# Strassen inside Strassen on one core: left parts, sums and the next input load are queued at other places around the output chunks

## The chip, the cores and the metric

The kernel runs on one NeuronCore of a Trainium2 chip. Five engines work on their own instruction queues, strictly in order, and wait for each other by semaphores: TensorE (PE in the profile, with PEld for its weight loads), VectorE (DVE), ScalarE (ACT), GpSimd (POOL) and SyncE (SP), which here only issues DMA transfers. The metric is the device time of one execution in microseconds (us). Matmuls write to PSUM; DVE and ACT read PSUM, POOL does not touch it here.

## The reference

For each of 128 batches b, x is a 128 x 1024 float32 matrix (channels by time). Two residual layers follow each other:

```
x = x + einsum('bct,bcd->bdt', x, weights[cond[b]])                 # 128x128 weight per batch
x = x + x @ W.T + scaling * (x @ A[adapter[b]].T) @ B[adapter[b]].T # W is 1024x1024, rank 16
```

The kernel uses that both layers are linear: it forms z = x (I + W^T) + low rank first, and then the output as (I + weight)^T z. Its precision is float32, made from a high and a low part of each operand: a product is three matmuls, high by high, low by high and high by low.

## The kernel before, in words

Batches are taken in pairs (64 pairs). A pair's two 128 x 1024 inputs and the 1024 x 1024 matrix are cut into halves of 512, and the two-by-two block product is done by Winograd's form of Strassen with seven products: product s is a left matrix (A11, or a sum S1, S2, S3, S4 of blocks, or A22) times a right matrix that stays in SBUF all the time. Product 3 (called P4 in the title; its left blocks are A12 and the like of *quarters*) is itself done by Strassen over blocks of 256 columns: seven small products in two groups, `group_1` and `group_2`, with their own left parts A12_, S1_, S2_, S4_, S3_, A22_ (`y_high`, `y_low`), their own sums on POOL (`y_sums_1`, `y_sums_2`) and their own combination on DVE (`add_p1_p6`, `add_p6`, `add_p1_p7`). The small products of an even and of an odd pair differ in where their right matrices lie (argument g, 0 or 1), and both take their blocks from two inputs in `x_raw`, one buffer per slot: an even pair uses slot 1, an odd pair slot 0.

For each product the left matrix's high part is made by ACT (`x_high`, line 838), its low part by DVE (`x_low`, line 1204): raw minus high. S1 to S4 are sums that POOL makes from the raw blocks (`left_sums_1`, `left_sums_2`).

A pair's z has four chunks of 128 x 512: Z11, Z22, Z12, Z21, finished in that order. A chunk goes through a chain of four: DVE adds the last accumulator to a held part (`z_sum`, line 1306), ACT casts the sum to the high part (`z_high`, line 909), DVE subtracts to get the low part (`z_low`, line 1313; for Z21 `z21_high` and `z21_low`, lines 895 and 1269), and PE multiplies by the batch's weight, three matmuls (`final`, lines 498 to 500). Then ACT or DVE copies the result out of PSUM (`out_copy`) and SP stores it.

PE's order in a loop round (an even pair, then an odd pair) is: product 0 with the last pair's Z12 chunk after its second of four steps; in an even pair the adapter products of the two pairs to come (`xa_product`, 64 short matmuls, line 483); `group_1`; product 1 (in an even pair with Z21's chunk in it); product 2; `group_2`; a low-rank matmul; product 4 (in an odd pair with Z21's chunk and two low-rank matmuls in it); product 5 with this pair's Z11 chunk after its second step; low-rank matmuls; the Z22 chunk. The left parts of the *next* pair's products 2, 0 and 1 are made at the end of the current pair, among the z chunks.

Every engine's order is written out by hand in `even_pair`, `odd_pair` (a Fori loop of 29 rounds, i = 2 to 30) and once more for the last two pairs. Pairs 1 to 3 have an order of their own. SP's order is in `step`: slot 1 is the step of an even pair, slot 0 that of an odd one. A step first reads indices out of SBUF (`picks`), then stores Z22 and Z12 of the pair before, Z21, and loads weights (`load_wc`) and the low-rank factors (`load_b`, eight transfers of 128 KB, into `b_sel`) for the next pair. Both input loads `load_x` of a round, 1 MB each, are issued in the odd pair's step.

Of the kernel before, what the change touches and what calls it, by code (L numbers as in the profile page):

```python
# [17 lines left out]
def bass_cond_then_lora(nc: bass.Bass, x_t, cond, adapter, cond_w, w_t, a_t, b_t, scalings, out):  # L18
# [52 lines left out]
    def at_pair(p):  # L71
        return 6 * p - 6 if first_pairs(p) else 5 * p - 2
# [21 lines left out]
    with ExitStack() as ctx:  # L94
# [200 lines left out]
        def _(sp):  # L295
# [80 lines left out]
            def step(p, i, slot, loads_x=True, loads=True):  # L376
# [7 lines left out]
                row, before, before1 = held(2 * p), held(2 * p - 2), held(2 * p - 1)  # L384
                if loads_x and slot == 0 and not first:
                    sums_made, a12_split = held(at_four(i, 1) + 4), held(at_y(i, 1) + A12_)
                    a22_split, parts_made = held(at_y(i, 1) + A22_), held(at_pair(p + 1))
                sp.wait_ge(out_diag_ready, 2 * p)
                store(before1, Z22)
                if loads_x and slot == 1 and first:  # L390

                    sp.wait_ge(y_lo_ready, at_y(2, 0))
                    sp.wait_ge(xa_done, p + 1)
                    load_x(p + 2, 1)
                elif loads_x and slot == 0 and not first:

                    sp.wait_ge(y_sum_ready, sums_made)
                    sp.wait_ge(y_lo_ready, a12_split)
                    load_x(p + 1, 1)

# [13 lines left out]
                if loads:  # L414
                    sp.wait_ge(wc_lo_ready, p + 1)
                    load_wc(conds)
                    sp.wait_ge(lr12_done, p + 1)
                    load_b(adapters, 0)
                    sp.wait_ge(lr1_done, p + 1)
                    load_b(adapters, 1)  # L420
                sp.wait_ge(out_diag_ready, 2 * p + 1)
                store(row, Z11)

# [34 lines left out]
        def _(pe):  # L458
# [224 lines left out]
            def even_pair(p, i, first=False):  # L683

                pe.wait_ge(z_lo_ready, 4 * p - 4)
                product(0, p, 1, lambda: final_z12(p))

# [68 lines left out]
            def odd_pair(p, i):  # L756
                pe.wait_ge(z_lo_ready, 4 * p - 4)
                product(0, p, 0, lambda: final_z12(p))

# [52 lines left out]
        def _(act):  # L812
# [284 lines left out]
            def even_pair(p, i):  # L1097
# [17 lines left out]
                x_high(2, p + 1, 0, i + 1)  # L1115
                x_high(0, p + 1, 0, i + 1)
                z_high(p, Z11, bank)
                keep_p4(i, 0)
                y_high(A12_, i, 1)
                y_high(S1_, i, 1)  # L1120
                z_high(p, Z22, bank)
                y_high(S2_, i, 1)
                x_high(1, p + 1, 0, i + 1)
                z_high(p, Z12, bank)
                out_copy(p, Z11)

            def odd_pair(p, i, last=False):
# [20 lines left out]
                z_high(p, Z22, bank)  # L1148
                out_copy(p, Z11)
                if not last:  # L1150
                    x_high(1, p + 1, 1, i + 1)
                z_high(p, Z12, bank)

# [20 lines left out]
        def _(dve):  # L1174
# [325 lines left out]
            def even_pair(p, i):  # L1500
# [16 lines left out]
                x_low(2, p + 1, 0)  # L1517
                x_low(0, p + 1, 0)
                z_sum(p, Z11, bank, i=i)
                z_low(p, Z11, bank)  # L1520
                add_p1_p7(i, 0)
                y_low(A12_, i, 1)
                z_sum(p, Z22, bank)
                y_low(S1_, i, 1)
                z_low(p, Z22, bank)
                y_low(S2_, i, 1)
                x_low(1, p + 1, 0)
                z_sum(p, Z12, bank)
                z_low(p, Z12, bank)

            def odd_pair(p, i, last=False):
                bank = a_ps[1]
                x_low(4, p, 0)
                sum_m1(p, i)
                out_copy(p - 1, Z12)
                xa_low(p, 1)
                y_low(S4_, i, 1)
                y_low(S3_, i, 1)
                y_low(A22_, i, 1)
                add_p1_p6(i, 1)  # L1540
                add_p6(i, 1)
                x_low(5, p, 0)
                sum_z21_even(p, i)
                if not last:
                    x_low(2, p + 1, 1)
                z21_low(p - 1, z21_a)
                add_p1_p7(i, 1)
                wc_low(p)
                z_sum(p, Z11, bank)
                if not last:  # L1550
                    x_low(0, p + 1, 1)
                z_low(p, Z11, bank)
                out_copy(p - 1, Z21)
                z_sum(p, Z22, bank)
                z_low(p, Z22, bank)
                if not last:
                    x_low(1, p + 1, 1)
                z_sum(p, Z12, bank)
                z_low(p, Z12, bank)

# [21 lines left out]
        def _(pool):  # L1582
# [91 lines left out]
            def even_pair(p, i):  # L1674
                y_sums_1(i, 0)
                left_sums_1(p + 1, 0, i)
                y_sums_2(i, 0)
                left_sums_2(p + 1, 0)
                wc_low(p)
                y_sums_1(i, 1)  # L1680
                wc_eye(p + 1)

            def odd_pair(p, i, last=False):

                y_sums_2(i, 1)
                if not last:
                    left_sums_1(p + 1, 1, i)
                    left_sums_2(p + 1, 1)
                    wc_eye(p + 1)

# [5 lines left out]
            even_pair(NP - 2, NP // 2 - 1)  # L1696
            odd_pair(NP - 1, NP // 2 - 1, last=True)

# [32 lines left out]
```

## Time and profile before

| what | us |
|---|---|
| median of 3 runs (1910.22 to 1914.92) | 1913.44 |
| the profiled execution | 1927.18 |
| its span, first to last instruction | 1925.0 |
| mean granted TensorE clock | 0.937 of full |
| busy: PE / DVE / ACT / POOL | 1665.2 / 1121.0 / 758.9 / 651.6 |

The profile is of one execution. Its instants are microseconds from the span's start. A row of the timeline gives start, duration, engine, line, operation and, in brackets, how long the engine stood idle before it and what released it. PE's busy time counts pipelined matmuls with modelled ends, so it says little on how close PE is to its best; the waits do. 1.00 is the higher clock level (2.4 GHz), 0.50 the lower (1.2 GHz); a number between them is a mean over the stretch.

### The profile page before, as it was taken

What the parts mean: (1) busy time and instruction counts of PE and PEld (TensorE: products, weight loads), DVE (VectorE), ACT (ScalarE), POOL (GpSimd) and SP (SyncE); (2) the same over time, 40 slices, a digit from 0 to 9 for tenths busy, and PEclk for the clock granted to TensorE, in tenths of its full rate; (3) what the DMA queues carried; (4) which work ended last, traced back from release to release, by engine and by line L of the source; (5) the groups of instructions that cost most, each with busy time, mean ns of one, the idle gap of its engine ahead of it and who ended that gap; (6) DMA issues with size and microseconds to landing.
All of it is one profiled execution on the core that took longest, in us unless ns stands there. A gap on an engine that the chain in (4) does not pass through costs nothing.

```text
span 1925.0 us, 34748 instructions
## 1 busy us (share of the span) xinstructions
PE 1665.2 (87%) x9592; PEld 1349.6 (70%) x9592; DVE 1121.0 (58%) x1817; ACT 758.9 (39%) x1609; POOL 651.6 (34%) x658
## 2 busy tenths in 40 slices
PE   9988888888888888888889888898888888898888
PEld 7776676766767667766667676776767766676766
DVE  8865555555555655556555555555555555555555
ACT  6543343333433434333344343343333333343343
POOL 1333233432334324343243432334323343233431
PEclk9999898989989999899999999999989998899999
DMA  7524342343423434234342344333433234343342
GB/s 264 151 95 139 117 131 82 120 139 104 137 88 120 139 110 136 84 120 139 118 130 82 120 141 124 122 88 114 144 120 123 82 120 139 101 134 94 120 139 74
DMA packets 119526, 233.05 MB, mean 121 GB/s; under 512 B 17875, under 2 KB 50901, under 8 KB 119509
## 3 DMA queue, kind: packets, MB, share of 16 engines
q1 hardware_dynamic: 118596, 231.15, 39.0%
q10 hardware_dynamic: 912, 1.70, 0.3%
q8 instruction: 7, 0.11, 0.0%
q14 instruction: 11, 0.08, 0.0%
HBM read 164.10 MB, written 68.68 MB: 121 GB/s over the span
## 4 chain that ended last, share of the span: by engine, by line
PE 49%; DVE 12%; SPq 9%; issue 9%; DMA 9%; ACT 7%; POOL 4%; DVEq 1%; POOLq 0%; ACTq 0%
PE a_ps L463 15%; PE b_ps L463 10%; DMA x_raw<-x_t_dram 8%; PE d_ps L474 5%; SPq L301 4%; ACT x_hi L838 4%; PE out_ps L498 4%; PE c_ps L474 4%; DVE z_parts L1313 4%; SPq L320 3%; PE xa_ps L483 3%; DVE z_parts L1269 3%; ACT z_parts L909 2%; PE out_ps L500 2%; PE out_ps L499 2%
## 5 line engine op out<-in xcount | busy, mean ns | idle before, releaser
L463 PE MATMUL a_ps<-w_parts,x_hi 128*128 128x512 f32 x1536 | 496.5, 406 | 0.2 <-ACT m L925 0.2
L1204 DVE TENSOR_TENSOR x_lo<-x_sum,x_hi 128x512 fp32r<-128x512 f32 x252 | 208.6, 828 | 322.8 <-ACT x_hi L838 322.7
L463 PEld LDWEIGHTS a_ps<-w_parts,x_hi 128*128 128x128 f32 x1536 | 302.9, 197 | 67.8 <-ACT m L925 0.6
L498 PE MATMUL out_ps<-z_parts,wc_hi 128*128 128x512 f32 x255 | 131.2, 515 | 252.3 <-DVE z_parts L1313 145.1
L463 PE MATMUL b_ps<-w_parts,x_hi 128*128 128x512 f32 x1008 | 335.7, 416 | 0.0
L463 PE MATMUL a_ps<-w_parts,x_lo 128*128 128x512 f32 x768 | 309.3, 403 | 0.0
L498 PEld LDWEIGHTS out_ps<-z_parts,wc_hi 128*128 128x128 f32 x255 | 52.4, 205 | 338.3 <-DVE z_parts L1313 209.5
L463 PEld LDWEIGHTS b_ps<-w_parts,x_hi 128*128 128x128 f32 x1008 | 200.0, 203 | 42.8 <-issue 0.2
L1595 POOL TENSOR_TENSOR x_sum<-x_raw 128x512 f32<-128x512 f32 x61 | 90.6, 1485 | 401.9 <-DMA x_raw<-x_t_dram 393.9
L838 ACT CAST x_hi<-x_sum 128x512 fp32r<-128x512 f32 x252 | 156.6, 622 | 128.0 <-PE a_ps L463 57.4
L463 PE MATMUL b_ps<-w_parts,x_lo 128*128 128x512 f32 x504 | 207.0, 411 | 0.0
L1638 POOL TENSOR_TENSOR wc_raw<-wc_raw,ident 128x128 f32<-128x128 f32 x124 | 55.9, 471 | 414.7 <-DMA wc_raw<-cond_w_dram 414.7
L463 PEld LDWEIGHTS a_ps<-w_parts,x_lo 128*128 128x128 f32 x768 | 151.0, 197 | 34.6
L909 ACT CAST z_parts<-m 128x512 fp32r<-128x512 f32 x128 | 79.2, 619 | 212.1 <-DVE m L1306 212.1
L1210 DVE TENSOR_TENSOR x_lo<-y_sum,x_hi 128x256 fp32r<-128x256 f32 x244 | 118.5, 515 | 70.3 <-ACT x_hi L850 66.4
L1204 DVE TENSOR_TENSOR x_lo<-x_raw,x_hi 128x512 fp32r<-128x512 f32 x67 | 47.9, 715 | 174.7 <-ACT x_hi L838 174.7
L1632 POOL TENSOR_TENSOR y_sum<-x_raw,y_sum 128x256 f32<-128x256 f32 x61 | 60.2, 987 | 256.4 <-DVE x_lo L1210 256.4
L850 ACT CAST x_hi<-y_sum 128x256 fp32r<-128x256 f32 x244 | 92.8, 404 | 127.9 <-PE d_ps L474 125.4
L1608 POOL TENSOR_TENSOR x_sum<-x_raw,x_sum 128x512 f32<-128x512 f32 x61 | 90.9, 1490 | 142.8 <-DVE x_lo L1204 142.8
L474 PE MATMUL c_ps<-w_parts,x_hi 128*128 128x256 f32 x732 | 136.6, 283 | 1.8 <-DVE x_lo L1210 1.8
L1313 DVE TENSOR_TENSOR z_parts<-m,z_parts 128x512 fp32r<-128x512 f32 x128 | 88.6, 692 | 61.2 <-ACT z_parts L909 61.0
L474 PEld LDWEIGHTS c_ps<-w_parts,x_hi 128*128 128x128 f32 x732 | 117.8, 191 | 7.1 <-DVE x_lo L1210 2.5
(166 smaller groups left out, 3187.9 us busy)
## 6 DMA issues: line engine op xcount, KB each, us to landing
b_sel<-b_scratch SPq DMA_DIRECT2D x508, 128.0 KB, 2.8
x_raw<-x_t_dram SPq DMA_DIRECT2D x63, 1024.0 KB, 5.6
out_dram<-out_a SPq DMA_DIRECT2D x128, 256.0 KB, 2.7
out_dram<-out_b SPq DMA_DIRECT2D x127, 256.0 KB, 2.0
a_sel<-a_t_dram SPq DMA_DIRECT2D x128, 128.0 KB, 4.9
wc_raw<-cond_w_dram SPq DMA_DIRECT2D x128, 64.0 KB, 2.0
arena<-w_t_dram SPq DMA_DIRECT2D x4, 512.0 KB, 7.0
x_raw<-x_t_dram SPq DMA_DIRECT2D x4, 256.0 KB, 5.8
```

Source lines behind the costliest of these rows:

```text
L301: return [sp.value_load(idx[0:1, bass.ds(2 * p + j, 1)], min_val=0, max_val=n - 1) for j in range(2)]
L463: mm = nc.tensor.matmul(bank[:, :], lhs[home[s]][:, t], w_parts[s][:, v, k, :], start=OPENS[s] and k == 0 and v == 0 and lhs is x_hi, stop ...
L474: mm = nc.tensor.matmul(bank[:, half * QUARTER:(half + 1) * QUARTER], lhs[:, t], right[v][:, k, :], start=opens and k == 0 and v == 0 and ...
L498: nc.tensor.matmul(o, wc_hi[:, j, :], zh, start=True, stop=False)
L838: nc.scalar.copy(x_hi[home(p)[s]][:, :], left(s, slot)).then_inc(y_hi_ready if s == 3 else x_hi_ready, 1)
L850: nc.scalar.copy(y_parts(n)[0], y_raw(n, g)).then_inc(y_hi_ready, 1)
L909: nc.scalar.copy(z_parts[c % 2][:, 0, :], src[:, :]).then_inc(z_hi_ready, 1)
L1204: nc.vector.tensor_tensor(x_lo[place][:, :], left(s, slot), x_hi[place][:, :].bitcast(F32), ALU.subtract).then_inc(y_lo_ready if s == 3 el ...
L1210: nc.vector.tensor_tensor(lo, y_raw(n, g), hi.bitcast(F32), ALU.subtract).then_inc(y_lo_ready, 1)
L1313: nc.vector.tensor_tensor(z_parts[c % 2][:, 1, :], src[:, :], z_parts[c % 2][:, 0, :].bitcast(F32), ALU.subtract).then_inc(z_lo_ready, 1)
L1595: nc.gpsimd.tensor_tensor(s1, a21, a22, ALU.add).then_inc(sum_ready, 1)
L1608: nc.gpsimd.tensor_tensor(s4, a12, s2, ALU.subtract).then_inc(sum_ready, 1)
```

## The change

Nothing is computed differently; instructions stand at other places in their engines' queues.

- **PE**: in the loop's pairs the Z12 chunk of the pair before stands behind product 0 instead of in its middle.
- **ACT and DVE, even pair**: the next pair's left part 0 (A11) moves from ahead of Z11's chain to behind Z22's sum; left part 1 (S1) moves behind Z12's chain; the three left parts A12_, S1_, S2_ of the odd pair's small products stand together ahead of Z22's sum. ACT copies Z11's output out before it casts Z12.
- **ACT and DVE, odd pair**: left part 2 (S2) moves on DVE from ahead of Z21's low part to behind it and behind `add_p1_p7`; left part 0 moves on DVE behind Z22's sum; left part 1 moves behind Z12's chain.
- **POOL**: `y_sums_2` of the odd pair's small products moves from the odd pair's start into the even pair, ahead of `wc_eye`.
- **SP**: the slot 1 input load moves from the odd pair's step into the even pair's step, behind the weight load; the store of Z11 follows it, and the eight `load_b` transfers come after both.

```diff
 # sync: step
-                elif loads_x and slot == 0 and not first:
-                    sp.wait_ge(y_sum_ready, sums_made)
-                    sp.wait_ge(y_lo_ready, a12_split)
-                    load_x(p + 1, 1)
...
                     load_wc(conds)
+                if loads_x and slot == 1 and not first:
+                    sp.wait_ge(y_sum_ready, sums_made)
+                    sp.wait_ge(y_lo_ready, a12_split)
+                    load_x(p + 2, 1)
+                if slot == 1 and not first:
+                    sp.wait_ge(out_diag_ready, 2 * p + 1)
+                    store(row, Z11)
+                if loads:
                     sp.wait_ge(lr12_done, p + 1)
                     load_b(adapters, 0)
                     sp.wait_ge(lr1_done, p + 1)
                     load_b(adapters, 1)
 # tensor: even_pair (not the first), and the same with slot 0 in odd_pair
-                product(0, p, 1, lambda: final_z12(p))
+                    product(0, p, 1)
+                    final_z12(p)
 # scalar: even_pair
                 x_high(2, p + 1, 0, i + 1)
-                x_high(0, p + 1, 0, i + 1)
                 z_high(p, Z11, bank)
                 keep_p4(i, 0)
                 y_high(A12_, i, 1)
                 y_high(S1_, i, 1)
+                y_high(S2_, i, 1)
+                x_high(0, p + 1, 0, i + 1)
                 z_high(p, Z22, bank)
-                y_high(S2_, i, 1)
+                out_copy(p, Z11)
+                z_high(p, Z12, bank)
                 x_high(1, p + 1, 0, i + 1)
-                z_high(p, Z12, bank)
-                out_copy(p, Z11)
 # scalar: odd_pair, its end
                 out_copy(p, Z11)
+                z_high(p, Z12, bank)
                 if not last:
                     x_high(1, p + 1, 1, i + 1)
-                z_high(p, Z12, bank)
 # gpsimd: even_pair
                 y_sums_1(i, 1)
+                y_sums_2(i, 1)
                 wc_eye(p + 1)
 # gpsimd: odd_pair
-                y_sums_2(i, 1)
```

The order of VectorE shows the rest. At the end of an even pair (here the copy behind the loop; x_lo3 and x_lo4 are the low parts for the small products, x_lo2, x_lo0 and x_lo1 the next pair's left parts 2, 0 and 1, m1 and m5 the sums of Z11 and Z22), before:

```order
L1204 TENSOR_TENSOR x_lo2<-x_sum1,x_hi2 128x512
L1204 TENSOR_TENSOR x_lo0<-x_raw0,x_hi0 128x512
L1306 TENSOR_TENSOR m1<-c_ps,m1 128x512
L1313 TENSOR_TENSOR z_parts0<-m1,z_parts0 128x512
L1242 TENSOR_TENSOR p2_b<-d_ps,p2_b 128x512
L1210 TENSOR_TENSOR x_lo3<-x_raw1,x_hi3 128x512
L1306 TENSOR_TENSOR m5<-a_ps0,m5 128x512
L1210 TENSOR_TENSOR x_lo4<-y_sum,x_hi4 128x256
L1313 TENSOR_TENSOR z_parts1<-m5,z_parts1 128x512
```

and now:

```order
L1216 TENSOR_TENSOR x_lo2<-x_sum1,x_hi2 128x512
L1318 TENSOR_TENSOR m1<-c_ps,m1 128x512
L1325 TENSOR_TENSOR z_parts0<-m1,z_parts0 128x512
L1254 TENSOR_TENSOR p2_b<-d_ps,p2_b 128x512
L1222 TENSOR_TENSOR x_lo3<-x_raw1,x_hi3 128x512
L1222 TENSOR_TENSOR x_lo4<-y_sum,x_hi4 128x256 x2
L1318 TENSOR_TENSOR m5<-a_ps0,m5 128x512
L1216 TENSOR_TENSOR x_lo0<-x_raw0,x_hi0 128x512
L1325 TENSOR_TENSOR z_parts1<-m5,z_parts1 128x512
```

Z11's sum (into m1) no longer stands behind x_lo0, and both halves of x_lo4 stand ahead of Z22's sum (into m5).

In the middle of an odd pair, still on VectorE (out_b holds Z21, c_ps the accumulator of the third small product; x_lo2 is the left part for the pair after), before:

```order
L1256 TENSOR_TENSOR out_b<-c_ps,out_b 128x512
L1203 ISA
L1204 TENSOR_TENSOR x_lo2<-x_sum1,x_hi2 128x512
L1267 REGISTER_ALU
L1268 REGISTER_ALU
L1269 TENSOR_TENSOR z_parts1<-out_b,z_parts1 128x512
```

and now:

```order
L1268 TENSOR_TENSOR out_b<-c_ps,out_b 128x512
L1279 REGISTER_ALU
L1280 REGISTER_ALU
L1281 TENSOR_TENSOR z_parts1<-out_b,z_parts1 128x512
L1251 REGISTER_ALU
L1252 REGISTER_ALU
L1254 TENSOR_TENSOR p2_b<-d_ps,p2_b 128x512
L1215 ISA
L1216 TENSOR_TENSOR x_lo2<-x_sum1,x_hi2 128x512
```

Z21's low part (into z_parts1) went ahead of x_lo2.

On SyncE, from the weight load of an even pair's step on (x_raw1 is slot 1's input, out_a holds Z11 and Z22), before:

```order
L308 DMA wc_raw<-cond_w_dram 128x128
L320 ISA
L320 DMA b_sel0<-b_scratch 32x1024 x4
L320 ISA
L320 DMA b_sel1<-b_scratch 32x1024 x4
L421 REGISTER_ALU
L327 ISA
L327 DMA out_dram<-out_a 128x512
```

and now:

```order
L308 DMA wc_raw<-cond_w_dram 128x128
L416 ISA
L417 ISA
L297 ISA
L297 DMA x_raw1<-x_t_dram 128x2x1024
L420 REGISTER_ALU
L327 ISA
L327 DMA out_dram<-out_a 128x512
L320 ISA
L320 DMA b_sel0<-b_scratch 32x1024 x4
L320 ISA
L320 DMA b_sel1<-b_scratch 32x1024 x4
```

The input load and the store of Z11 stand ahead of the low-rank factors' transfers; before, the load came in the next step, behind that step's index reads and its first store.

## Rows read from the trace of the kernel before

**Rows 1.** The page, busy time of each engine:

```profile
PE 1665.2 (87%) x9592; PEld 1349.6 (70%) x9592; DVE 1121.0 (58%) x1817; ACT 758.9 (39%) x1609; POOL 651.6 (34%) x658
```

**Rows 2.** Waits: who waited for whom, us, times, longest:

```profile
PE out_ps L498 <- DVE z_parts L1313: 145.1, 131, 4.3
PE out_ps L498 <- DVE z_parts L1269: 104.3, 29, 4.7
```

**Rows 3.** Stretches of PE: from:to, length, busy (matmuls), clock, DMA:

```profile
40.00:60.00 20.00, 19.94 (x88) 1.00 0.56 175
906.08:923.81 17.73, 17.73 (x154) 1.00 0.15 55
926.12:930.17 4.05, 4.05 (x12) 0.62 0.00 0
951.31:954.45 3.14, 3.14 (x7) 0.50 0.00 0
1870.45:1925.00 54.55, 46.55 (x295) 0.99 0.23 76
```

**Rows 4.** Timeline of PE, adapter products: first, two in mid-run, last of 30:

```profile
121.16 1.95 PE L483 MATMUL xa_ps<-x_raw,a_sel 128*32 128x128 f32 x64
...
906.08 1.96 PE L483 MATMUL xa_ps<-x_raw,a_sel 128*32 128x128 f32 x64
...
965.90 1.96 PE L483 MATMUL xa_ps<-x_raw,a_sel 128*32 128x128 f32 x64
...
1870.45 1.95 PE L483 MATMUL xa_ps<-x_raw,a_sel 128*32 128x128 f32 x64
```

**Rows 5.** Timeline of an even pair's end, DVE, ACT and PE, around Z11:

```profile
918.43 1.28 DVE L1204 TENSOR_TENSOR x_lo<-x_sum,x_hi 128x512 fp32r<-128x512 f32 x1 [2.03 <-ACT x_hi L838]
...
922.64 0.62 ACT L838 CAST x_hi<-x_raw 128x512 fp32r<-128x512 f32 x1 [4.25 <-PE a_ps L463]
...
923.91 0.68 DVE L1306 TENSOR_TENSOR m<-c_ps,m 128x512 f32<-128x512 f32 x1
925.38 0.69 DVE L1313 TENSOR_TENSOR z_parts<-m,z_parts 128x512 fp32r<-128x512 f32 x1 [0.78 <-ACT z_parts L909]
...
926.12 0.50 PE L498 MATMUL out_ps<-z_parts,wc_hi 128*128 128x512 f32 x1 [2.15 <-DVE z_parts L1313]
```

**Rows 6.** Timeline of the odd pair behind it, five engines, around Z21:

```profile
939.45 0.41 SPq L297 DMA_DIRECT2D x_raw<-x_t_dram  x1
...
945.16 1.30 POOL L1595 TENSOR_TENSOR x_sum<-x_raw 128x512 f32<-128x512 f32 x1 [13.54 <-DMA x_raw<-x_t_dram]
...
947.85 0.62 ACT L838 CAST x_hi<-x_sum 128x512 fp32r<-128x512 f32 x1 [1.39 <-POOL x_sum L1597]
...
949.51 1.74 DVE L1269 TENSOR_TENSOR z_parts<-out_b,z_parts 128x512 fp32r<-128x512 f32 x1
...
951.31 0.80 PE L498 MATMUL out_ps<-z_parts,wc_hi 128*128 128x512 f32 x1 [3.65 <-DVE z_parts L1269]
```

**Rows 7.** Timeline of PE: Z12 and Z22 chunks of that odd pair, and of the last:

```profile
933.22 0.50 PE L498 MATMUL out_ps<-z_parts,wc_hi 128*128 128x512 f32 x1 [0.66 <-DVE z_parts L1313]
...
960.24 0.50 PE L498 MATMUL out_ps<-z_parts,wc_hi 128*128 128x512 f32 x1
...
1896.49 0.50 PE L498 MATMUL out_ps<-z_parts,wc_hi 128*128 128x512 f32 x1 [0.59 <-DVE z_parts L1313]
...
1917.18 0.50 PE L498 MATMUL out_ps<-z_parts,wc_hi 128*128 128x512 f32 x1
```

**Rows 8.** Timeline, that round: POOL's small sums, SP's factor loads, their first use:

```profile
919.25 1.07 POOL L1625 TENSOR_TENSOR y_sum<-y_sum,x_raw 128x256 f32<-128x256 f32 x1
...
929.75 0.73 POOL L1632 TENSOR_TENSOR y_sum<-x_raw,y_sum 128x256 f32<-128x256 f32 x1 [7.80 <-DVE x_lo L1210]
...
930.11 3.63 SPq L320 DMA_DIRECT2D b_sel<-b_scratch  x8
...
945.88 0.40 PE L490 MATMUL a_ps<-b_sel,xa_t 128*128 128x512 f32 x1
```

More of the change, by code:

```diff
@@ L384, in step @@
                 row, before, before1 = held(2 * p), held(2 * p - 2), held(2 * p - 1)
-                if loads_x and slot == 0 and not first:
-                    sums_made, a12_split = held(at_four(i, 1) + 4), held(at_y(i, 1) + A12_)
-                    a22_split, parts_made = held(at_y(i, 1) + A22_), held(at_pair(p + 1))
+                if loads_x and not first:
+                    if slot == 1:
+                        sums_made, a12_split = held(at_four(i, 1) + 4), held(at_y(i, 1) + A12_)
+                    else:
+                        a22_split, parts_made = held(at_y(i, 1) + A22_), held(at_pair(p + 1))
                 sp.wait_ge(out_diag_ready, 2 * p)
@@ L420, in step @@
                     load_b(adapters, 1)
-                sp.wait_ge(out_diag_ready, 2 * p + 1)
-                store(row, Z11)
+                if slot == 0 or first:
+                    sp.wait_ge(out_diag_ready, 2 * p + 1)
+                    store(row, Z11)
             conds, adapters = picks(1)
@@ L685, in even_pair @@
                 pe.wait_ge(z_lo_ready, 4 * p - 4)
-                product(0, p, 1, lambda: final_z12(p))
+                if first:
+                    product(0, p, 1, lambda: final_z12(p))
+                else:
+                    product(0, p, 1)
+                    final_z12(p)
                 pe.wait_ge(xa_lo_ready, 2 * p)
@@ L757, in odd_pair @@
                 pe.wait_ge(z_lo_ready, 4 * p - 4)
-                product(0, p, 0, lambda: final_z12(p))
+                product(0, p, 0)
+                final_z12(p)
                 pe.wait_ge(z_sum_ready, 3 * p)
@@ L1517, in even_pair @@
                 x_low(2, p + 1, 0)
-                x_low(0, p + 1, 0)
                 z_sum(p, Z11, bank, i=i)
@@ L1522, in even_pair @@
                 y_low(A12_, i, 1)
+                y_low(S1_, i, 1)
+                y_low(S2_, i, 1)
                 z_sum(p, Z22, bank)
-                y_low(S1_, i, 1)
+                x_low(0, p + 1, 0)
                 z_low(p, Z22, bank)
-                y_low(S2_, i, 1)
-                x_low(1, p + 1, 0)
                 z_sum(p, Z12, bank)
                 z_low(p, Z12, bank)
+                x_low(1, p + 1, 0)
             def odd_pair(p, i, last=False):
@@ L1543, in odd_pair @@
                 sum_z21_even(p, i)
+                z21_low(p - 1, z21_a)
+                add_p1_p7(i, 1)
                 if not last:
                     x_low(2, p + 1, 1)
-                z21_low(p - 1, z21_a)
-                add_p1_p7(i, 1)
                 wc_low(p)
                 z_sum(p, Z11, bank)
-                if not last:
-                    x_low(0, p + 1, 1)
                 z_low(p, Z11, bank)
@@ L1554, in odd_pair @@
                 z_sum(p, Z22, bank)
+                if not last:
+                    x_low(0, p + 1, 1)
                 z_low(p, Z22, bank)
+                z_sum(p, Z12, bank)
+                z_low(p, Z12, bank)
                 if not last:
                     x_low(1, p + 1, 1)
-                z_sum(p, Z12, bank)
-                z_low(p, Z12, bank)
             pair_2(2, 1)
@@ L1680, in even_pair, with odd_pair @@
                 y_sums_1(i, 1)
+                y_sums_2(i, 1)
                 wc_eye(p + 1)
-            def odd_pair(p, i, last=False):
-                y_sums_2(i, 1)
[L1686 to L1689, printed above, removed]
+            def odd_pair(p, i):
+                left_sums_1(p + 1, 1, i)
+                left_sums_2(p + 1, 1)
+                wc_eye(p + 1)
             pair_2(2, 1)
@@ L1696, in _ @@
             even_pair(NP - 2, NP // 2 - 1)
-            odd_pair(NP - 1, NP // 2 - 1, last=True)
 _INS = ["x_t", "cond", "adapter", "cond_w", "w_t", "a_t", "b_t", "scalings"]
```

## The prediction

> **What bounds the kernel now.** I read the page's busy times first. PE is busy 87% of the span and the next engine, DVE, 58% [rows 1], so PE is the candidate, and the question is what the other 13% and PE's slow stretches are. The view of waits answers the first half. Nearly all of PE's idle time ends on the first matmul of a final chunk (line 498), released by the low part of Z11, Z22 or Z12 (145.1 us, 131 times) or by that of Z21 (104.3 us, 29 times) [rows 2]: 249.4 us in all. No input load, product or small product appears there. A single chunk is late because something else stands ahead of it in the queue of DVE or ACT, which the timeline shows at two places.
>
> *Even pair, Z11.* DVE has finished the left part before at 918.43 + 1.28 = 919.7. Z11's accumulator is long complete, but the next row in DVE's queue is left part 0 of the next pair, and ACT's cast for it waits 4.25 us until product 4 has freed its buffer, at 922.64. Z11's sum therefore starts at 923.91, its low part at 925.38, and PE, due at 923.81 by the end of its dense stretch [rows 3], starts at 926.12 after 2.15 us idle [rows 5].
>
> *Odd pair, Z21.* PE idles 3.65 us. Z21's low part starts at 949.51, behind left part 2 of the next pair. That one needs the sum S2, cast by ACT at 947.85, made by POOL from 945.16 on out of an input that SP requested at 939.45 [rows 6]. A load request that is late by SP's order holds up an output chunk that has nothing to do with it.
>
> The second half is the clock. Behind the two long waits PE's granted clock is 0.62 over 4.05 us (12 matmuls) and 0.50 over 3.14 us (7 matmuls) [rows 3]: the lower level, 1.2 GHz, for a good part of the first stretch and the whole of the second. At the higher level a 512-column matmul costs 20.00/88 = 0.227 us (40 to 60 us, clock 1.00) [rows 3], so the 19 matmuls lost 7.19 - 4.31 = 2.9 us. The dense stretches of [rows 3] with no long wait ahead of them have clock 1.00, the longest over 20 us.
>
> **The round without waits.** One round (adapter products to adapter products) lasts 965.90 - 906.08 = 59.82; the mean of 29 rounds is (1870.45 - 121.16)/29 = 60.32 [rows 4]. What PE alone needs can be put together from rows of this trace:
>
> - adapter products to the place of Z11's chunk: 17.73, dense, clock 1.00 [rows 3];
> - from there to the Z12 slot: Z11 (3 matmuls), half of product 5 (6), two low-rank, Z22 (3), half of product 0 (6): 20 x 0.227 = 4.54;
> - from Z12 to Z22 of the odd pair: 27.02 in the round shown, but 1917.18 - 1896.49 = 20.69 in the last pair, 63 [rows 7]. That pair has no next pair, so no left part 2, 0 or 1 and no input load stands among its chunks. It is what the odd pair costs once they are out of the way, and it is measured, not modelled;
> - Z22, product 0, Z12: 18 x 0.227 = 4.09.
>
> Together 47.05 us, 12.8 less than the round shown. Where Z12 stands inside or behind product 0 does not alter this sum.
>
> **The change part by part.** *Left part 0 behind Z22's sum (even pair).* Z11's sum can start at 919.7. From sum to PE the chain takes 926.12 - 923.91 = 2.21 [rows 5], so Z11 is ready at 921.9, 1.9 us before it is due: the 2.15 us and the slow stretch behind go. What is late next? DVE now does Z11's low part (921.2, chain 1.47 after the sum), `add_p1_p7`, A12_, S1_, S2_ and then Z22's sum. At 0.69 each, as the row of 925.38 has it, Z22's sum starts by 924.6, product 4 being done at 922.64, and the chunk is ready by 926.8. PE is due there 11 matmuls behind 923.81, at 926.3. So Z22 may be 0.5 late at worst, 0 if the half-size S1_ and S2_ take less than a full-size op.
>
> *Z12 behind product 0, its chain ahead of left part 1.* Due at 926.3 + 15 x 0.227 = 929.7. Its sum starts when product 5 is done (about 925.9) and DVE is through Z22's low part (926.8), so it is ready by 929.0. The 0.66 of [rows 7] goes, with 0.7 to spare. Left part 1 now ends some 0.7 later, and PE needs it only after `group_1`.
>
> *POOL's sums and the input load (SP).* S2_'s low part is done by 924.6, POOL's two sums, each 0.73 to 1.07 [rows 8], by 926.7. They started at 929.75 before. SP then requests the slot 1 input at 926.8, not 939.45: it passes the index reads, two stores and eight factor loads. With 5.71 from request to POOL (939.45 to 945.16) and 2.69 to S2 (to 947.85) [rows 6] the sum is there at 935.2. In the round shown the low-rank matmul ahead of product 4 comes 945.88 - 933.22 = 12.66 behind Z12 [rows 7, 8]; in the new round, with the Z12 slot at 906.08 + 22.27 = 928.35, that is 941.0. Left part 2 is needed by nobody before that: 5.8 us of cover.
>
> *Factor loads behind the load.* This is the cost side. Before, they were requested from 930.11 on and first used at 945.88 [rows 8]. Now SP waits for POOL, requests the input, stores Z11 and requests the factors from 927.6 to 931.2 (3.63 for eight). Served strictly in order at the rate of the input, 5.7 us per MB, they land at 926.8 + 5.7 x 2.25 = 939.6, against a use at 941.0. Hidden, with 1.4 to spare; without that cover every missing microsecond is one of PE's.
>
> *Left part 2 behind Z21's low part (odd pair).* Takes the 3.65 and the 0.50 stretch away even if the input came late: the last pair, with nothing ahead of Z21, is the measure.
>
> *POOL beside DVE.* POOL's four sums of the next input move from beside Z21 to beside the low parts S4_, S3_ and A22_ of the odd pair, and its small sums to beside Z22's chain. In this trace a DVE low part that ran beside POOL took 1.74 instead of 0.69 [rows 5, 6], 1.05 more. S4_ to A22_ have several us of cover before `group_2`, Z22 has none. The Trainium skill ("SBUF — State Buffer", section "Who interferes with whom") says that a DVE instruction with two SBUF inputs and a GpSimd instruction that reads SBUF exclude each other for a whole instruction, whoever comes first. By that rule Z22 could lose a full POOL sum in every round, and by the row the loss is 1.05: a round of 48.9 and some 1582 us. The 1.74 agrees with the rule, but not every meeting of the two shows it.
>
> *What is left over.* The lower bound is 0 (47.05). The upper is four chunks late by the 0.66 of [rows 7] each, 2.6. I take 0.75, nearer to the lower end, since in the last pair Z22 and Z21 came with next to no wait: 47.8 us.
>
> **The sum.** Up to the first adapter product of the loop nothing moves: 121.16. 29 rounds x 47.8 = 1386.2. The rest of the trace, 54.55 [rows 3], loses the even pair's 2.15 and 0.66: 51.7. Span 1559.1. The profiled execution lasts 1927.18 with a span of 1925.0, so 2.2 lie around it: 1561.3. The median of the runs is 1913.44/1927.18 = 0.9929 of the profiled one: 1550 us. One microsecond per round is 29 us.
>
> **The rivals.** *A, the factors come late.* If transfers run slower than 5.7 us per MB beside the stores, PE waits at the low-rank matmul of the odd pair. For it: only 1.4 us of cover by the in-order reckoning. Against it: that reckoning takes the slowest service. Price 1 to 4, say 2.5 us per round: 1622.
>
> *B, the wait changes its place to a left part.* Left part 0 now stands behind A12_, S1_, S2_ on ACT, and S2_ needs POOL's sum that ended at 919.25 + 1.07 = 920.3 [rows 8]. ACT comes to S2_ after Z11's cast (920.4 plus 0.62) and A12_'s, so not before 921.6: 1.3 of cover. If POOL falls 3 us back in the shorter round, ACT stands 1.7, and Z22 and product 0 of the odd pair wait: 1.7 to 2 plus some slow clock: 1610.
>
> *C, the load does not come earlier.* If SP is held at another wait and the input lands when it did, Z21 is still free, but the low part S2 blocks Z11's sum of the odd pair. Then only the even pair's 2.15, 0.66 and 1.3 of clock, and part of Z21's 3.65, are won: a round of 52 to 54, 1675 to 1730.
>
> *D, slower.* SP stands at POOL's sums with the factor loads and Z11's store behind it, in order. This decides the sign if the factors land over 12.8 us behind their use, at 953.8, so a request of the input at 941.0 or later. POOL's sums would have to end 14 us later than worked out; even in the order of before they ended by 931.8. If they ended at 944, the round would be 3 us longer than before, 2000 us.
>
> **Chances.** Forecast as worked out (rounds of 47 to 49.7, 1529 to 1605): 0.68. A 0.11, B 0.10, C 0.07, D 0.02, no change at all 0.02. The range of 8 in 10 runs from 1520, below the floor by the spread of single runs, to 1640, which takes in A and B. Faster by over 0.3%, about what a measurement of this kernel can tell from no change, holds for everything but D and nothing: 0.96; same 0.02; slower 0.02.
>
> **What would show it.** Right: PE's waits on the first matmul of a final chunk under 60 us in all; a round of 47 to 49; clock 1.00 almost throughout; the slot 1 input requested some 20 us into the round (before 33); POOL waiting for DVE or the low part instead of 13.5 us for the input. Wrong: PE waiting for a DMA into b_sel (A), ACT idle ahead of S2_ (B), the request still behind the factor loads (C), or a clock that falls although PE never waits, which no row here shows.

## The result and the profile after

The changed kernel takes 1544.81 us (median of 4 runs, 1543.62 to 1545.47); the kernel before took 1914.18 us beside it (4 runs, 1910.22 to 1916.56). The ratio is 0.8071, 95% interval 0.8057 to 0.8086. The forecast was 1550 us, with a range from 1520 to 1640. The profiled execution of the changed kernel took 1544.78 us, with a span of 1542.9.

The page of the changed kernel: the busy times and the granted clock in forty slices (9 stands for 90% or more).

```profile
PE 1525.9 (99%) x9592; PEld 1289.8 (84%) x9592; DVE 1149.3 (74%) x1817; ACT 755.2 (49%) x1609; POOL 679.7 (44%) x658
PEclk9999999999999999999999999999999999999999
```

PE does the same 9592 matmuls as in [rows 1] and is now busy 99% of the span. Its busy time has fallen by 139 us too, without one matmul less: a matmul at the lower clock, and the first one after a wait, count as longer busy (0.80 for the first one behind Z21's wait in [rows 6], 0.39 for the same one below). The mean granted clock is 0.998, where it was 0.937. DVE's busy time rose by 28 us and POOL's by the same: more of their instructions run beside each other and are stretched, like the rows of 1.14 and 1.74 below, and PE does not wait for them.

Two rows of the waits of the changed kernel (who waited for whom: us in all, times, longest), POOL's for the input and the only one of PE on a final chunk's low part:

```profile
POOL x_sum L1607 <- DMA x_raw<-x_t_dram: 118.0, 26, 4.7
PE out_ps L505 <- DVE z_parts L1325: 6.5, 5, 4.2
```

The two rows of PE in [rows 2], 249.4 us, have shrunk to 6.5 us in all, and 4.18 of that is in pair 3, ahead of the rounds. Within the 29 rounds the view lists no wait of PE at all. PE's rows at the rounds' beginnings, the first, two in mid-run and the last of 30, answer to [rows 4]:

```profile
119.75 1.95 PE L490 MATMUL xa_ps<-x_raw,a_sel 128*32 128x128 f32 x64
...
735.07 1.96 PE L490 MATMUL xa_ps<-x_raw,a_sel 128*32 128x128 f32 x64
...
782.38 1.95 PE L490 MATMUL xa_ps<-x_raw,a_sel 128*32 128x128 f32 x64
...
1492.32 1.95 PE L490 MATMUL xa_ps<-x_raw,a_sel 128*32 128x128 f32 x64
```

The mean round is (1492.32 - 119.75)/29 = 47.33 us, where it was 60.32; every round lies between 47.29 and 47.49. One window over the round shown (length, PE busy and matmuls, then PEld, DVE, ACT, POOL, the clock, DMA) has PE busy for all but 0.11 us, at the higher clock:

```profile
735.07:782.38 47.31, 47.20 (x302) 40.04 (x301) 34.69 (x57) 23.09 (x50) 21.84 (x22) 1.00 0.49 150
```

The even pair's end, DVE and PE, around Z11 and Z22, answers to [rows 5]:

```profile
747.41 0.95 DVE L1216 TENSOR_TENSOR x_lo<-x_sum,x_hi 128x512 fp32r<-128x512 f32 x1 [1.66 <-ACT x_hi L850]
748.28 0.68 DVE L1318 TENSOR_TENSOR m<-c_ps,m 128x512 f32<-128x512 f32 x1
749.75 0.69 DVE L1325 TENSOR_TENSOR z_parts<-m,z_parts 128x512 fp32r<-128x512 f32 x1 [0.78 <-ACT z_parts L921]
...
752.23 0.68 DVE L1318 TENSOR_TENSOR m<-a_ps,m 128x512 f32<-128x512 f32 x1
752.83 0.85 DVE L1216 TENSOR_TENSOR x_lo<-x_raw,x_hi 128x512 fp32r<-128x512 f32 x1
753.69 1.14 DVE L1325 TENSOR_TENSOR z_parts<-m,z_parts 128x512 fp32r<-128x512 f32 x1
...
752.78 0.39 PE L505 MATMUL out_ps<-z_parts,wc_hi 128*128 128x512 f32 x1
755.28 0.39 PE L505 MATMUL out_ps<-z_parts,wc_hi 128*128 128x512 f32 x1
```

Z11's sum follows left part 2 at once, its low part is done at 750.44, and PE takes it at 752.78: 2.3 us of cover where there were 2.15 of wait. Left part 0 now stands between Z22's sum and low part. That low part is stretched to 1.14 beside POOL, ends at 754.83, and still has 0.45 of cover.

The odd pair behind it, SP, POOL, DVE and PE, answers to [rows 6] and [rows 8]:

```profile
754.54 0.38 SPq L297 DMA_DIRECT2D x_raw<-x_t_dram  x1
755.72 4.13 SPq L320 DMA_DIRECT2D b_sel<-b_scratch  x8
...
760.01 1.44 POOL L1607 TENSOR_TENSOR x_sum<-x_raw 128x512 f32<-128x512 f32 x1 [4.45 <-DMA x_raw<-x_t_dram]
...
770.17 0.69 DVE L1281 TENSOR_TENSOR z_parts<-out_b,z_parts 128x512 fp32r<-128x512 f32 x1 [0.77 <-ACT z_parts L907]
771.38 0.68 DVE L1216 TENSOR_TENSOR x_lo<-x_sum,x_hi 128x512 fp32r<-128x512 f32 x1
...
769.85 0.40 PE L497 MATMUL a_ps<-b_sel,xa_t 128*128 128x512 f32 x1
771.47 0.39 PE L505 MATMUL out_ps<-z_parts,wc_hi 128*128 128x512 f32 x1
775.39 0.50 PE L505 MATMUL out_ps<-z_parts,wc_hi 128*128 128x512 f32 x1
```

The input is requested 19.5 us into the round instead of 33.4, POOL waits 4.45 for it instead of 13.54, Z21's low part waits only for its own cast, and neither Z21 (771.47) nor Z11 (775.39) shows a wait. Z11 has next to nothing to spare, though: its low part ends at 775.34, and its first matmul takes 0.50 and not 0.39.

### The profile page after: what moved, and what is told of

Same layout as the page of the kernel before. It is cut to its first block, busy times and chain, and to the rows that moved or that the text cites. A ratio compares the mean times of both kernels' runs of the same rounds, so it can differ in the third digit from the quotient of the medians.

```text
span 1542.9 us, 34777 instructions
## 1 busy us (share of the span) xinstructions
PE 1525.9 (99%) x9592; PEld 1289.8 (84%) x9592; DVE 1149.3 (74%) x1817; ACT 755.2 (49%) x1609; POOL 679.7 (44%) x658
## 4 chain that ended last, share of the span: by engine, by line
PE 85%; DVE 8%; ACT 4%; issue 3%; DVEq 0%; ACTq 0%; POOL 0%; POOLq 0%
PE a_ps L470 30%; PE b_ps L470 16%; PE d_ps L481 12%; PE c_ps L481 8%; PE xa_ps L490 4%; PE out_ps L505 4%; PE out_ps L507 3%; PE out_ps L506 3%; DVE m L1318 3%; ACT z_parts L921 3%; DVE z_parts L1325 2%; PE a_ps L497 1%; DVE out_b L1376 1%; ACT wc_hi L960 1%; PE a_ps L512 1%
## 5 line engine op out<-in xcount | busy, mean ns | idle before, releaser
L470 PE MATMUL a_ps<-w_parts,x_hi 128*128 128x512 f32 x1536 | 474.9, 390 | 0.2 <-ACT m L937 0.2
L470 PE MATMUL b_ps<-w_parts,x_hi 128*128 128x512 f32 x1008 | 313.1, 392 | 0.0
L1216 DVE TENSOR_TENSOR x_lo<-x_sum,x_hi 128x512 fp32r<-128x512 f32 x252 | 190.7, 757 | 97.3 <-ACT x_hi L850 97.1
L1650 POOL TENSOR_TENSOR wc_raw<-wc_raw,ident 128x128 f32<-128x128 f32 x124 | 84.0, 698 | 371.9 <-DMA wc_raw<-cond_w_dram 371.9
L1222 DVE TENSOR_TENSOR x_lo<-y_sum,x_hi 128x256 fp32r<-128x256 f32 x244 | 184.2, 787 | 65.9 <-ACT x_hi L862 65.0
L470 PEld LDWEIGHTS b_ps<-w_parts,x_hi 128*128 128x128 f32 x1008 | 185.8, 189 | 36.2 <-issue 0.2
L1325 DVE TENSOR_TENSOR z_parts<-m,z_parts 128x512 fp32r<-128x512 f32 x128 | 103.9, 812 | 53.9 <-ACT z_parts L921 53.4
L505 PE MATMUL out_ps<-z_parts,wc_hi 128*128 128x512 f32 x255 | 106.7, 418 | 9.7 <-DVE z_parts L1325 6.5
L470 PEld LDWEIGHTS b_ps<-w_parts,x_lo 128*128 128x128 f32 x504 | 94.9, 188 | 20.5
L481 PE MATMUL c_ps<-w_parts,x_lo 128*128 128x256 f32 x366 | 103.6, 283 | 0.0
L506 PE MATMUL out_ps<-z_parts,wc_hi 128*128 128x512 f32 x255 | 99.9, 392 | 0.0
```

The costliest lines, as they stand in the source:

```text
L470: mm = nc.tensor.matmul(bank[:, :], lhs[home[s]][:, t], w_parts[s][:, v, k, :], start=OPENS[s] and k == 0 and v == 0 and lhs is x_hi, stop ...
L481: mm = nc.tensor.matmul(bank[:, half * QUARTER:(half + 1) * QUARTER], lhs[:, t], right[v][:, k, :], start=opens and k == 0 and v == 0 and ...
L505: nc.tensor.matmul(o, wc_hi[:, j, :], zh, start=True, stop=False)
L506: nc.tensor.matmul(o, wc_hi[:, j, :], zl, start=False, stop=False)
L1216: nc.vector.tensor_tensor(x_lo[place][:, :], left(s, slot), x_hi[place][:, :].bitcast(F32), ALU.subtract).then_inc(y_lo_ready if s == 3 el ...
L1222: nc.vector.tensor_tensor(lo, y_raw(n, g), hi.bitcast(F32), ALU.subtract).then_inc(y_lo_ready, 1)
```

## The experiments

Each kernel is the changed kernel with one part undone, one cost added or, in the last case, one more part done, or the kernel before with one part done. Where two theories are named, the first is the expectations' queue theory and the second their load theory. A round is the distance from adapter product to adapter product. The ratios are to the kernel before as it ran beside them: 1913.33 us for the two swaps and the two of the load, 1907.67 for left part 0 done alone, 1909.98 for the other four.

**The input load back in the odd step.** All else stays as in the changed kernel.

```diff
                 elif loads_x and slot == 0 and not first:
+                    sp.wait_ge(y_sum_ready, sums_made)
+                    sp.wait_ge(y_lo_ready, a12_split)
+                    load_x(p + 1, 1)
...
-                if loads_x and slot == 1 and not first:
-                    ...
-                    load_x(p + 2, 1)
```

> The changed kernel, with the slot 1 input load alone put back into the odd pair's step. Queue theory (a chunk waits for what stands ahead of it in its engine's queue, and only for that): Z21 stays free, since S2 stands behind it, but S2's low part now comes about 38.6 us into the round and blocks Z11's sum of the odd pair, which is some 1.2 to 2 us late: 1590 us, 1575 to 1610. Load theory (the gain of the odd pair is the earlier input): PE waits there by several us with slow clock behind it, 1650 or more. If the load's place were of no matter: 1545.

1660.86 us (1657.59 to 1660.99), ratio 0.8678, 0.8659 to 0.8698; the mean round is 51.33, 4.00 longer. POOL, DVE and PE in the odd pair of the round that begins at 735.16, and the clock behind (one window: length, PE, PEld, DVE, ACT, POOL, clock, DMA):

```profile
769.93 1.29 POOL L1605 TENSOR_TENSOR x_sum<-x_raw 128x512 f32<-128x512 f32 x1 [13.95 <-DMA x_raw<-x_t_dram]
...
773.61 1.11 DVE L1214 TENSOR_TENSOR x_lo<-x_sum,x_hi 128x512 fp32r<-128x512 f32 x1 [1.24 <-ACT x_hi L848]
774.65 1.50 DVE L1368 TENSOR_TENSOR wc_lo<-wc_raw,wc_hi 128x256 fp32r<-128x256 f32 x1
...
771.83 0.50 PE L503 MATMUL out_ps<-z_parts,wc_hi 128*128 128x512 f32 x1
...
778.28 0.50 PE L503 MATMUL out_ps<-z_parts,wc_hi 128*128 128x512 f32 x1 [2.30 <-DVE z_parts L1323]
```

```profile
777.90:780.30 2.40, 2.02 (x6) 1.59 (x7) 2.22 (x5) 0.87 (x3) 0.00 (x0) 0.67 0.18 69
```

Each theory got half. Z21 is free although the input lands as late as before (771.83, no wait), so its wait was one of DVE's order, as the first theory said. But the late left part 2 now stands ahead of Z11's chain, which comes 2.30 late. The first theory had counted on this and put its price far too low: the row after left part 2, which runs beside POOL, takes 1.50 instead of 0.42, and the clock falls behind the wait, to 0.67 in this window. As a mechanism this is rival C of the prediction, whose round of 52 to 54 came out at 51.3.

**The swap on DVE alone, in the kernel before.**

```diff
-                if not last:
-                    x_low(2, p + 1, 1)
                 z21_low(p - 1, z21_a)
+                if not last:
+                    x_low(2, p + 1, 1)
```

> The kernel before, with one edit: in the odd pair left part 2 stands behind Z21's low part and add_p1_p7 on VectorE. Queue theory: Z21's wait of 3.65 us and the 1.5 us lost to the slow clock behind it go, Z11 of the odd pair waits some 1.9 us instead of 0.7 since S2 and left part 0 still stand ahead of it: a round of 55.9, 1800 us (1780 to 1830). Load theory: the input comes as late as ever, so about 1914 or a few us under it.

1865.42 us (1853.95 to 1870.98), ratio 0.9740, 0.9696 to 0.9784: 1.7 us a round and not 4, so the first theory's 1800 was missed too. Its waits:

```profile
PE out_ps L498 <- DVE z_parts L1313: 225.8, 127, 4.2
PE out_ps L498 <- DVE z_parts L1269: 2.2, 8, 0.3
```

Z21's 104.3 us of [rows 2] are gone, and 80.7 of them have come back on the other row: Z11 of the odd pair waits 2.1 to 3.3 in every round. Without the earlier load the swap hands most of the wait to the next chunk.

**The swap undone in the changed kernel**, left part 2 ahead of Z21's low part again (the reverse of the diff above).

> The changed kernel, with left part 2 put back ahead of Z21's low part on VectorE in the odd pair (the input still comes early). Queue theory: S2 is there in time, but ACT casts it behind Z21's high part, so Z21's low part ends 1.2 us later than now, 0.5 to 0.9 us beyond PE's due time: 1570 us (1555 to 1580). Load theory: 1545, no change.

1574.44 us (1573.67 to 1575.44), ratio 0.8232, 0.8216 to 0.8249, as expected. Z21's chunk waits the same in every round:

```profile
784.26 0.39 PE L470 MATMUL a_ps<-w_parts,x_lo 128*128 128x512 f32 x1
785.35 0.50 PE L505 MATMUL out_ps<-z_parts,wc_hi 128*128 128x512 f32 x1 [0.70 <-DVE z_parts L1281]
785.69 0.39 PE L506 MATMUL out_ps<-z_parts,wc_hi 128*128 128x512 f32 x1
```

The round is 48.31, so a wait that the trace shows as 0.70 costs 0.98. The further 0.28, called a restart here, lies on both sides of the wait. The trace counts a wait from the modelled end of the matmul before (784.26 and 0.39 more), but in a dense stream the next one would have started 0.227 after 784.26: 0.16. And the second matmul starts 0.34 after the first (785.35 to 785.69) instead of 0.227: 0.11.

**The earlier load alone, in the kernel before**, with POOL's `y_sums_2` and the order of SP's stores that go with it, and nothing of PE, ACT and DVE.

```diff
+                if loads_x and slot == 1 and not first:
+                    sp.wait_ge(y_sum_ready, sums_made)
+                    sp.wait_ge(y_lo_ready, a12_split)
+                    load_x(p + 2, 1)
...
                 y_sums_1(i, 1)
+                y_sums_2(i, 1)
                 wc_eye(p + 1)
...
-                y_sums_2(i, 1)
```

> The kernel before, with the input load and POOL's small sums of the change alone (SP asks for slot 1 in the even pair's step). Load theory and queue theory agree that Z21's wait shrinks, and differ in what is left: queue theory says Z21 still waits 1.1 us behind S2's low part and Z11 of the odd pair 1.2, no slow clock behind Z21, a round of 56.2, 1810 us (1785 to 1840); load theory says that the odd pair is then as good as in the changed kernel, some 1730.

1789.58 us (1787.62 to 1794.20), ratio 0.9365, 0.9342 to 0.9387: 4.3 us a round, within the first theory's range and far from the second's 1730. Z21 still waits 0.70 and Z11 of the odd pair 0.90 to 0.93; the even pair's 2.16 is untouched. Rounds of 55.0, 55.7 and 56.3 follow each other, and what differs first is the clock behind the same 2.16, and after it the waits of the next chunks (three successive rounds, windows as above):

```profile
695.90:698.90 3.00, 2.79 (x11) 1.98 (x11) 2.56 (x5) 1.44 (x4) 0.00 (x0) 1.00 0.00 0
750.92:753.92 3.00, 3.00 (x10) 2.46 (x11) 2.56 (x5) 1.14 (x3) 0.00 (x0) 0.75 0.00 0
806.65:809.65 3.00, 3.00 (x8) 2.40 (x9) 2.56 (x5) 1.14 (x3) 0.00 (x0) 0.56 0.00 0
```

**Left part 0 ahead of Z11's chain again, in the changed kernel's even pair.**

```diff
 # scalar                                  # and x_low(0, p + 1, 0) the same way on vector
+                x_high(0, p + 1, 0, i + 1)
                 z_high(p, Z11, bank)
...
                 y_high(S2_, i, 1)
-                x_high(0, p + 1, 0, i + 1)
```

> The changed kernel, with left part 0 of the even pair (its cast and its low part) put back ahead of Z11's chain. Queue theory: Z11's sum waits for product 4 again, PE stands 2.15 us, A12_, S1_ and S2_ come later too and with them Z22 by up to 1 us, and where the clock falls behind such a wait 1.3 us more: 1640 to 1680, 1660. If the clock does not fall: 1607 to 1635. If Z11 was no cause: 1545.

1662.82 us (1661.10 to 1664.81), ratio 0.8708, 0.8684 to 0.8732. The time is the expected one, but is made up otherwise. The waits and the clock behind the first, in one round of 51.2 (3.9 more):

```profile
753.67 0.50 PE L505 MATMUL out_ps<-z_parts,wc_hi 128*128 128x512 f32 x1 [2.15 <-DVE z_parts L1325]
757.61 0.50 PE L505 MATMUL out_ps<-z_parts,wc_hi 128*128 128x512 f32 x1 [0.96 <-DVE z_parts L1325]
```

```profile
753.67:756.67 3.00, 2.98 (x11) 1.99 (x11) 2.42 (x5) 1.07 (x4) 1.10 (x2) 1.00 0.00 0
```

The 2.15 of [rows 5] is back to the hundredth, but its clock loss is not, in any round. The expectation had counted 1.3 for it; in its place stand two restarts of 0.28 and the whole of Z22's wait, for which up to 1 us was expected: 2.15 + 0.96 + 0.56 make 3.67 of the 3.9.

**Left part 0 behind Z22's sum, in the kernel before**, the same step done alone.

```diff
 # vector                                  # and x_high(0, p + 1, 0, i + 1) the same way on scalar
                 x_low(2, p + 1, 0)
-                x_low(0, p + 1, 0)
                 z_sum(p, Z11, bank, i=i)
...
                 z_sum(p, Z22, bank)
+                x_low(0, p + 1, 0)
```

> The kernel before, with left part 0 of the even pair behind Z22's sum on ACT and DVE and nothing else changed. If each chunk's wait is a cost of its own, the 2.15 us at Z11 go, with the 0.28 us that a restart of PE costs (0.98 a round for a wait of 0.70 in the kernel with the odd swap undone), and in those rounds in which the clock fell behind it another 1 us or so: 2.4 to 3.4 a round, 70 to 100 us, some 1825 us. Z21's wait stays near 3.6. If the waits are handed on (the load's request and POOL's sums keep their own pace, so that Z21 becomes later by what Z11 wins), Z21's wait grows to 5 or more and the gain is under 40 us: over 1875 us.

1800.43 us (1795.40 to 1804.10), ratio 0.9442, 0.9418 to 0.9466: 3.7 us a round, a little over the upper figure of the expectation. Z21's wait did not grow:

```profile
PE out_ps L498 <- DVE z_parts L1269: 98.4, 29, 4.2
```

Some of the wait was handed on all the same, to a chunk that the expectation does not name: Z12 of the even pair now waits 1.31 to 1.53 in every round, 1.40 in the mean, where it waited 0.87. In the profiled executions the round is 55.97, 4.35 shorter. PE's waits in the rounds are 187.3 us instead of 239.7, which is 1.81 of that a round; 114 restarts instead of 152 are 0.37. The rest, 2.2, is left over, and the clock did change: behind Z21's 3.65 it was 0.50 [rows 3], and here it differs from round to round.

```profile
334.57 0.50 PE L498 MATMUL out_ps<-z_parts,wc_hi 128*128 128x512 f32 x1 [3.44 <-DVE z_parts L1269]
...
389.57 0.50 PE L498 MATMUL out_ps<-z_parts,wc_hi 128*128 128x512 f32 x1 [3.27 <-DVE z_parts L1269]
```

```profile
334.57:337.57 3.00, 3.00 (x13) 2.50 (x14) 1.58 (x3) 0.85 (x2) 0.00 (x0) 1.00 0.00 0
389.57:392.57 3.00, 3.00 (x10) 2.40 (x11) 1.58 (x3) 0.85 (x2) 0.00 (x0) 0.72 0.00 0
```

**Z12's chunk in the middle of product 0 again, in the changed kernel.**

```diff
-                    product(0, p, 1)
-                    final_z12(p)
+                product(0, p, 1, lambda: final_z12(p))
...
```

> The changed kernel, with Z12's chunk put back into the middle of product 0 in the loop. Queue theory: Z12's low part is ready 0.1 us after that place in one pair and 0.3 in the other, so 0.4 us per round: 1556 (1548 to 1565). Rival: the waits of 0.66 and 1.0 us of before come back in full, 1595. If Z12's place is of no matter: 1545.

1557.25 us (1556.60 to 1559.09), ratio 0.8153, 0.8135 to 0.8172; 0.43 us a round, as expected. The view of waits shows none of it (PE waits 6.6 us for Z's low parts, against 6.5): delays this short escape it.

**The factor loads later in the changed kernel**, by eight more index reads on SP ahead of them.

```diff
+                if slot == 1 and not first and loads_x:
+                    for _ in range(4):
+                        pick(cond_sb, n_cond, p)
                 if loads:
                     sp.wait_ge(lr12_done, p + 1)
                     load_b(adapters, 0)
```

> The changed kernel, with eight more index reads (results unused) on SP ahead of the factor loads in the even pair's step, about 5.7 us. In-order reckoning of the prediction (1.4 us of cover): the factors land 4.3 us late, 1670. By the landings in the trace of the changed kernel (requests end at 759.85, 4.0 us to landing, used at 769.85: 6 us of cover): 1545 to 1555.

1544.74 us (1544.62 to 1545.04), ratio 0.8087, 0.8065 to 0.8108: no change against 1544.81. In the round that begins at 735.04 SP's rows are

```profile
754.51 0.38 SPq L297 DMA_DIRECT2D x_raw<-x_t_dram  x1
755.15 0.35 SPq L327 DMA_DIRECT2D out_dram<-out_a  x1
760.72 3.64 SPq L320 DMA_DIRECT2D b_sel<-b_scratch  x8
```

so the requests go out 5.0 us later than in the changed kernel (755.72), and PE still waits for none of them. The prediction's reckoning had left 1.4. How late they land is told with rival A below.

**An attempt at more: pair 3.** The one long wait left in the changed kernel is Z11's in pair 3, behind the quarter sums of the right matrix that DVE makes once.

```diff
 # vector, pair 3
+                n4_quarters_1()
...
+                n4_quarters_2()
-                dve.wait_ge(m1_ready, p + 1)
-                nc.vector.memset(p2_b[:, :], 0.0).then_inc(p2_cleared, 1)
-                n4_quarters()
...
+                dve.wait_ge(m1_ready, p + 1)
+                nc.vector.memset(p2_b[:, :], 0.0).then_inc(p2_cleared, 1)
```

> The changed kernel, with pair 3 ahead of the loop put in the same manner: on VectorE the eight quarter sums of the right matrix stand in two halves where it idles, and the clearing of p2_b behind Z11's low part, so that Z11's sum does not stand behind them. Queue theory: PE's wait of 4.18 us for Z11 there goes, with some 1.5 us of slow clock behind it: 1539 (1538 to 1541). Rival: the sums land on another chain there and PE waits elsewhere: 1543 to 1546.

1544.23 us (1542.09 to 1545.09), ratio 0.8081, 0.8062 to 0.8100: nothing that can be told from the changed kernel. PE's waits of pair 3 and of the round behind it:

```profile
107.59 0.51 PE L505 MATMUL out_ps<-z_parts,wc_hi 128*128 128x512 f32 x1 [2.39 <-DVE z_parts L1326]
...
121.98 0.50 PE L481 MATMUL c_ps<-w_parts,x_hi 128*128 128x256 f32 x2 [0.67 <-DVE x_lo L1222]
```

The 4.18 became 2.39, but PE, which comes sooner, now waits 0.67 for a small left part at the next round's beginning, and that round takes 48.31 instead of 47.49: half of the gain is given back, and the rest is within the noise. The left part itself is not later than in the changed kernel (its row on DVE starts at 121.50 instead of 122.03). The run with the late factors, in which pair 3 is untouched, shows the same wait of 0.67 there and a first round of 48.25, so it looks like the next limit at that place and not like a cost of the edit. The first expectation, 1539, was missed; the rival's 1543 to 1546 came out.

## Why the prediction was right, and where it was not

**The bound.** PE was the bound and is. 12.99 us went from each round (60.32 to 47.33). The round of before that the prediction reads accounts for them. Besides the waits of [rows 5, 6, 7] it has two more:

```profile
957.57 0.50 PE L498 MATMUL out_ps<-z_parts,wc_hi 128*128 128x512 f32 x1 [0.67 <-DVE z_parts L1313]
...
963.64 0.50 PE L498 MATMUL out_ps<-z_parts,wc_hi 128*128 128x512 f32 x1 [1.03 <-DVE z_parts L1313]
```

The five waits, 2.15 + 0.66 + 3.65 + 0.67 + 1.03, are 8.16; five restarts of 0.28 are 1.4; with the 2.9 of slow clock that the prediction worked out this is 12.46, and 59.82 less that is 47.36. Over all 29 rounds the waits are 239.7 us, 8.27 a round, and 152 restarts 1.5, which leaves 3.2 of the 12.99 to the clock. The restart was in no term of the prediction's. It cost nothing there, because the prediction put the new round together from stretches without waits instead of taking the waits off the old one. By the waits and the clock alone the round shown would have come to 48.8.

**The steps of the round.** Counted from the round's beginning:

- Z11 was to be ready at 15.8 and was at 15.4; PE came to it at 17.7, as said.
- Z22 was to be ready at 20.7 against 20.2, 0.5 late at worst. It was ready at 19.8: the two half-size low parts together take 0.75, so the better end held.
- Z12 was to be ready at 22.9, PE to come at 23.6. It was ready at 22.3, PE at 23.6.
- The input was to be requested at 20.7 and was at 19.5.
- Left part 2's sum was to be there at 29.1 and was at 27.7, POOL's second sum ending at 762.81.
- The low-rank matmul was to come at 34.9 and came at 34.8.

The floor of 47.05 was met within 0.28. The leftovers, taken at 0.75, were too many, and the rounds 13.6 us too long in the sum: 29 x (47.8 - 47.33). The head was 1.4 shorter (119.75 instead of 121.16) and the tail 50.6 instead of 51.7.

**Two errors that cancel.** The span came out 16.2 us below the forecast's 1559.1. The time came out only 5 below the forecast's 1550, because the factor 0.9929 from a profiled execution to the median of the runs, 11 us, did not hold for the changed kernel: its profiled execution and its median agree within 0.1 us. The rounds of before vary with the waits and the clock behind them (59.35 to 61.93), and its profiled execution was longer than every timed one. But waits alone do not make such an offset: with the load back the profiled execution took 1660.78 against a median of 1660.86, and with left part 0 done alone 1798.03 against 1800.43. So the factor was one execution's own deviation. Without it the forecast would have been 1561, 1% too long; that the two errors offset each other was luck.

**Rival A's cover** was the step with the worst size. By 5.7 us per MB, strictly in order, the factors left 1.4. In the changed kernel's round shown, and in the round with the late requests (eight issues, from the first start to the last; then the time from issue to landing):

```profile
L320 SPq DMA_DIRECT2D b_sel<-b_scratch x8: 315/370/817, 755.7 to 759.5; - x8
DMA to landing us min/median/max: 5.2/5.4/5.6
```

```profile
L320 SPq DMA_DIRECT2D b_sel<-b_scratch x8: 316/370/371, 760.7 to 764.0; - x8
DMA to landing us min/median/max: 2.4/2.7/3.0
```

So the last factor landed at about 765.0, and its use is at 769.85: 4.9 us of cover. From the input's request to that landing are 10.5 us for 2.25 MB, where the reckoning took 12.8; the input itself was also requested 1.2 earlier in the round than reckoned. With requests 5.0 us later the last one landed only 2.0 later, at about 767.0, since each took 2.4 to 3.0 us instead of 5.2 to 5.6; 2.8 of cover were left, and nothing was lost. (The expectation of that run took 4.0 us to landing, which is the median of all factor transfers of the kernel and not of these.) A's 0.11 was set by the 1.4 and was too much.

**Rival C** did not happen, but its mechanism is real and large: the load put back costs 4.0 a round, and its price of 52 to 54 was close. **Rival B** did not happen: ACT's casts of the three small left parts hold up nothing. **Rival D** did not happen either.

**POOL beside DVE.** The row that the prediction weighed, 1.74 for a low part beside POOL, recurs in the changed kernel:

```profile
762.94 1.74 DVE L1222 TENSOR_TENSOR x_lo<-y_sum,x_hi 128x256 fp32r<-128x256 f32 x2 [0.81 <-ACT x_hi L862]
```

where the same pair of half-size low parts takes 0.75 when it starts without POOL (751.55). Z22's own low part was stretched to 1.14, by 0.45 and not by the 1.05 that the prediction took, and 0.45 of cover was left. The round of 48.9 did not come, since nothing that was stretched stood last. By the rule of the Trainium skill ("SBUF — State Buffer", section "Who interferes with whom") the two exclude each other for a whole instruction, at worst for a full POOL sum. The trace agrees that the two hold each other up (1.74 and 1.14), and Z22 did not meet the worst of it.

**What each part is worth.** Done alone in the kernel before: the earlier load 4.3 us a round, left part 0 behind Z22's sum 3.7, the swap in the odd pair 1.7; together 9.6 of 12.7 (by the medians, before rounding). Undone alone in the changed kernel: 4.0, 3.9, 1.0, and Z12's place 0.4; together 9.3 (by the rounds of the traces). The rest is in the steps not tried apart (left parts 0 and 1 of the odd pair and left part 1 of the even pair) and in the clock, which the parts share; how it divides was not measured.

## What to carry to other kernels

When a wait stands in an in-order queue, ask what is behind it before the wait is moved: the swap alone gave 1.7 us a round, because the next chunk in DVE's queue took most of the wait over, and became clean only with the load that fed the late item. Put the new time together from stretches of the trace that are free of the wait (the last pair, which has no successor) instead of taking waits off the old time: each wait has a restart, and some a slow clock, that the view of waits does not list. And do not carry a factor that comes from a single execution of the old kernel, as the one from the profiled execution to the median, over to the new one.

## What the runs showed of the hardware that was not expected

- A wait of PE costs 0.28 us more than its length in the trace (0.70 shown, 0.98 in the round); 0.16 of it is how the trace counts the wait, 0.11 the late start of the second matmul.
- The clock behind a wait does not follow from the wait's length. In the 3 us behind the same 2.16 it was 1.00, 0.75 and 0.56 in successive rounds of 55 to 56 us; behind the same 2.15 it stayed at 1.00 in every round of 51.2 us; and behind 3.44 it was 1.00 where behind 3.27 it was 0.72. What decides it was not found.
- Behind the 1 MB input load eight transfers of 128 KB took 5.2 to 5.6 us each to land; requested 5.0 us later, 2.4 to 3.0.
- SP's eight additional index reads delayed the next requests by 5.0 us, 0.6 each.
